# The output projection in two fp16 parts, three products each, and a reordering of ScalarE's work

## The diff under test

For batches 1 to 3 ScalarE writes O, times 16, as fp16 (`o_hi`), VectorE writes the rest as fp16 (`o_lo`), and only VectorE's instruction signals `o_done`, for which both the projection and the next use of the bank wait. The weights, times 64, are split in the same way in steps 4 to 7: GpSimd the high part, VectorE the low one. The projection takes hi x hi, hi x lo and lo x hi. Batch 0 stays in float32. ScalarE's tail phases of place "0" now come after the second copy of the transposed probabilities, those of place "a" ahead of the scan's decays, `copy_out(j, 0)` ahead of the first decays, and GpSimd's `skip(0)` after the first `scale_rows`. `res3` shares the memory of `resid`, and the parts of O that of `o_sb`.

```diff
+        wp_hi = sb("wp_hi", [P, NH, HID], F16)
+        wp_lo = sb("wp_lo", [P, NH, HID], F16)
-        res3 = sb("res3", [P, T // P, HID])
+        res3 = resid
+        o_16 = o_sb[:].rearrange("p h s -> p (h s)").bitcast(F16).rearrange("p (k h s) -> p k h s", k=2, h=QPG)
+        o_hi, o_lo = o_16[:, 0, :, :], o_16[:, 1, :, :]
...
# TensorE, project(i, pair)
+                if b and pair == 0:
+                    pe.wait_ge(wp_lo_done, g + 1)
                 for h in (2 * pair, 2 * pair + 1):
+                    if b:
+                        for a in range(2):
+                            acc = proj_ps[:, a * HID:(a + 1) * HID]
+                            hi, lo = o_hi[:, h, a * P:(a + 1) * P], o_lo[:, h, a * P:(a + 1) * P]
+                            pe.matmul(acc, hi, wp_hi[:, g * QPG + h, :], start=g == h == a == 0, stop=False,
+                                      skip_group_check=True)
+                            pe.matmul(acc, hi, wp_lo[:, g * QPG + h, :], start=False, stop=False, skip_group_check=True)
+                            m = pe.matmul(acc, lo, wp_hi[:, g * QPG + h, :], start=False,
+                                          stop=g == NKV - 1 and h == QPG - 1, skip_group_check=True)
+                        continue
...
# ScalarE, copy_out(i, pair)
+                if i < NKV:
+                    act.activation(o_sb[:, two, :].rearrange("p h s -> p (h s)"), o_ps, ACT.Copy).then_inc(o_done, 1)
+                else:
+                    act.activation(o_hi[:, two, :].rearrange("p h s -> p (h s)"), o_ps, ACT.Copy,
+                                   scale=O_SCALE).then_inc(o_hi_done, 1)
...
# ScalarE, the step
-                phases(tail_at(ACT_TAIL, s, "0"))
                 if s == 0:
                     dt_copy(0, 0)
                 if i < NG:
...
                     bottom_exp(i, 3)
                 if j >= 0:
                     pt_copy(j, 1)
+                phases(tail_at(ACT_TAIL, s, "0"))
...
                     pt_copy(j, 2)
+                if j >= 0:
+                    copy_out(j, 0)
+                phases(tail_at(ACT_TAIL, s, "a"))
                 if s == 1:
                     scan_decay(0)
                     scan_decay(1)
-                if j >= 0:
-                    copy_out(j, 0)
                 if s > 1 and 2 * s < TILES:
                     scan_decay(2 * s)
-                phases(tail_at(ACT_TAIL, s, "a"))
...
# VectorE
+            def o_low(i, pair):
+                two = slice(2 * pair, 2 * pair + 2)
+                dve.wait_ge(o_hi_done, 2 * (i - NKV) + pair + 1)
+                if i == NKV and pair == 0:
+                    dve.wait_ge(proj_done, 2 * NKV)
+                dve.scalar_tensor_tensor(out=o_lo[:, two, :].rearrange("p h s -> p (h s)"), in0=o_ps, scalar=O_SCALE,
+                                         in1=o_hi[:, two, :].rearrange("p h s -> p (h s)"), op0=ALU.mult,
+                                         op1=ALU.subtract).then_inc(o_done, 1)
+
+            def wp_low(g):
+                w = slice(g * QPG, (g + 1) * QPG)
+                dve.wait_ge(wp_hi_done, g + 1)
+                dve.scalar_tensor_tensor(out=wp_lo[:, w, :], in0=wp_f[:, w, :], scalar=W_SCALE, in1=wp_hi[:, w, :],
+                                         op0=ALU.mult, op1=ALU.subtract).then_inc(wp_lo_done, 1)
...
# VectorE, the step
                     row_max(i, 1)
                     row_max(i, 2)
+                if j - 1 >= NKV:
+                    o_low(j - 1, 1)
...
+                if j >= NKV and tail_at(DVE_TAIL, s, "a"):
+                    o_low(j, 0)
                 if i < NG:
                     invert_sums(i)
...
                 if s:
                     scan(t1)
+                if j >= NKV and not tail_at(DVE_TAIL, s, "a"):
+                    o_low(j, 0)
+                if s:
                     times_c(t1)
+                if 4 <= s < 8:
+                    wp_low(s - 4)
                 phases(tail_at(DVE_TAIL, s, "b"))
 
+            o_low(NG - 1, 1)
...
# GpSimd, the step
-            skip(0)
             for s in range(STEPS):
                 if s == 6:
                     skip(1)
+                if 4 <= s < 8:
+                    w = slice((s - 4) * QPG, (s - 3) * QPG)
+                    pool.tensor_scalar(wp_hi[:, w, :], wp_f[:, w, :], W_SCALE, 1.0, ALU.mult, ALU.mult).then_inc(wp_hi_done, 1)
                 if s:
                     accumulate(2 * s - 2)
                 if 0 < s < NG:
                     scale_rows(s)
+                if s == 1:
+                    skip(0)
```

More of the change, by code:

```diff
@@ L35 @@
 KV_OUT = 1.0 / W_SCALE
+O_SCALE = 16.0
+PROJ_OUT = 1.0 / (W_SCALE * O_SCALE)
 MASKED = -3.0e38
@@ L223, in decoder_kernel @@
         sig_step, z_done = sem("sig_step"), sem("z_done")
+        wp_hi_done, wp_lo_done, o_hi_done = sem("wp_hi_done"), sem("wp_lo_done"), sem("o_hi_done")
         last_top, last_mix = sem("last_top"), sem("last_mix")
@@ L674, in copy_out @@
                     act.wait_ge(proj_done, 2 * (i - 1) + pair + 1)
-                act.activation(o_sb[:, 2 * pair:2 * pair + 2, :].rearrange("p h s -> p (h s)"), o_ps,
-                               ACT.Copy).then_inc(o_done, 1)
+                two = slice(2 * pair, 2 * pair + 2)
[4 more added lines that the diff above has]
+                                   scale=O_SCALE).then_inc(o_hi_done, 1)
             def scan_decay(t):
@@ L986, in add_projection @@
                 r = resid[:, 2 * b:2 * b + 2, :].rearrange("p a n -> p (a n)")
-                dve.tensor_tensor(r, proj_ps, r, ALU.add).then_inc(proj_added, 1)
+                if b:
+                    dve.scalar_tensor_tensor(out=r, in0=proj_ps, scalar=PROJ_OUT, in1=r, op0=ALU.mult,
+                                             op1=ALU.add).then_inc(proj_added, 1)
+                else:
+                    dve.tensor_tensor(r, proj_ps, r, ALU.add).then_inc(proj_added, 1)
                 dve.wait_ge(proj_added, b + 1)
```

## The computation

```python
# block 1: attention, 16 heads of 128 in 4 key/value groups, causal
qkv = einsum('bsh,ph->bsp', x, weight_qkv)          # per group 4 q, 1 k, 1 v
attn = softmax(mask(q @ k.T / sqrt(128)))
out = (attn @ v).reshape(b, s, 16 * 128)            # O
x = layernorm(x + einsum('bse,he->bsh', out, weight_proj))
# block 2: selective scan over ctx (256 channels, 16 states), gated with x
state = state * exp(dt * A) + (dt * u) * B_t;  y = sum(state * C_t) + D * u
x = layernorm(x + y * silu(x))
# block 3: relu FFN and an expert weighted by the top two gate logits
x = layernorm(x + relu(x @ W_up.T) @ W_down.T + sum(softmax(top2)) * (x @ W_expert))
```

## The kernel as it stood

| stretch, us | PE | DVE | ACT | POOL |
|---|---|---|---|---|
| whole span, busy us | 292.3 | 252.8 | 227.7 | 158.8 |
| 94 to 112 (18 us) | 18.00 | 17.79 | 12.56 | 11.85 |
| 112 to 130 | 15.62 | 17.59 | 15.19 | 15.90 |
| 130 to 148 | 16.23 | 17.78 | 13.93 | 9.99 |
| 148 to 166 | 17.34 | 13.05 | 12.62 | 9.03 |
| 166 to 184 | 18.00 | 12.00 | 10.96 | 5.19 |
| 184 to 202 | 18.00 | 17.33 | 15.39 | 8.63 |

### Its profile

The page is one execution under the profiler, slowest core; times in us unless marked ns, Lnnn a source line. Parts: engine busy times, 40 slices in busy tenths (PEclk is TensorE's granted clock), DMA queues, the critical chain, the costliest instruction groups (busy, mean ns, idle before and its releaser), DMA issues. The chain is left out here.

```text
span 327.5 us, 5448 instructions
## 1 busy us (share of the span) xinstructions
PE 292.3 (89%) x1890; PEld 245.6 (75%) x1890; DVE 252.8 (77%) x318; ACT 227.7 (70%) x641; POOL 158.8 (48%) x184
## 2 busy tenths in 40 slices
PE   4996847999899997979999999899999996778993
PEld 3654727888789985868888989788889895667662
DVE  0493899949299999994939999949579999773744
ACT  2596865977877779595747897859577969472422
POOL 2177279473616798836260726381805354941200
PEclk9998997999999999999999999999999999799999
DMA  7989104584915325658190336482821555346001
GB/s 235 345 287 317 69 0 144 154 211 82 222 21 153 81 90 123 183 96 217 33 218 19 122 72 165 94 216 62 222 50 64 131 130 128 66 96 128 2 0 64
DMA packets 17722, 41.84 MB, mean 128 GB/s; under 512 B 3224, under 2 KB 8864, under 8 KB 17696
## 3 DMA queue, kind: packets, MB, share of 16 engines
q0 software_dynamic: 4032, 14.68, 24.7%
q1 hardware_dynamic: 13664, 26.82, 24.0%
HBM read 25.64 MB, written 1.18 MB: 82 GB/s over the span
## 5 line engine op out<-in xcount | busy, mean ns | idle before, releaser
L1230 POOL TENSOR_SCALAR e_sb<-e_sb,rsum 128x128 f32<-128x128 f32 (+1 forms) x128 | 111.2, 887 | 45.6 <-DVE rsum L920 45.6
L939 DVE TENSOR_TENSOR_SCAN wqkv_f<-wqkv_f 128x1024 f32<-128x1024 f32 x32 | 73.1, 2285 | 3.0 <-DMA y_sb<-wqkv_f 2.4
L427 PE MATMUL proj_ps<-wp_f,o_sb 128*128 128x256 f32 x256 | 61.7, 384 | 1.0 <-ACT o_sb L675 1.0
L1223 POOL DMA_DIRECT2D y_sb<-wqkv_f x28 | 23.3, 832 | 75.0 <-DVE wqkv_f L948 61.6
L691 ACT ACTIVATE wqkv_f<-dt,a_mat 128x255 f32<-128x255 f32 x128 | 53.9, 496 | 5.0 <-DVE wqkv_f L1120 2.9
L916 DVE TENSOR_REDUCE negmax<-s_ps 128x2 f32<-128x512 f32 (+1 forms) x48 | 31.5, 682 | 30.8 <-PE s_ps L379 29.5
L427 PEld LDWEIGHTS proj_ps<-wp_f,o_sb 128*128 128x128 f32 x256 | 46.9, 193 | 6.8 <-ACT o_sb L675 1.5
L675 ACT ACTIVATE o_sb<-o_ps 128x512 f32<-128x512 f32 x32 | 19.1, 596 | 40.6 <-PE o_ps L414 40.6
L413 PE MATMUL o_ps<-pt_sb,kv_sb 128*128 128x256 f32 x128 | 39.6, 392 | 6.2 <-ACT o_sb L675 4.9
L314 PE MATMUL w_ps<-xT_hi,wqkv_hi 128*128 128x256 f16 x150 | 41.0, 273 | 0.4 <-ACT q_sb L638 0.3
L401 PE MATMUL pt_ps<-ident,e_sb 128*128 128x128 f32 x192 | 32.3, 277 | 9.7 <-ACT pt_sb L669 9.7
(11 more groups left out here) (177 smaller groups left out, 521.5 us busy)
## 6 DMA issues: line engine op xcount, KB each, us to landing
y_sb<-wqkv_f POOLq DMA_DIRECT2D x28, 512.0 KB, 4.7
b_row<-bc_rows SPq DMA_DIRECT2D x16, 512.0 KB, 5.0
c_row<-bc_rows SPq DMA_DIRECT2D x16, 512.0 KB, 4.1
wp_f<-in_wpT SPq DMA_DIRECT2D x1, 2048.0 KB, 14.1
wqkv_f<-in_wqkvT SPq DMA_DIRECT2D x1, 1536.0 KB, 8.6
resid<-in_x SPq DMA_DIRECT2D x1, 1024.0 KB, 5.4
wqkv_f<-in_wqkvT SPq DMA_DIRECT2D x1, 768.0 KB, 7.4
xT_f<-in_xT SPq DMA_DIRECT2D x1, 768.0 KB, 15.5
```

The costliest lines, as they stand in the source:

```text
L427: m = pe.matmul(proj_ps[:, a * HID:(a + 1) * HID], o_sb[:, h, a * P:(a + 1) * P], wp_f[:, g * QPG + h, :], start=g == h == a == 0, stop=g ...
L939: dve.tensor_tensor_scan(h_st[:, t % 2, :], decay[:, t % 2, :], drive[:, t % 2, :], 0.0, ALU.mult, ALU.add).then_inc(scan_done, 1)
L1230: pool.tensor_scalar(e, e, rsum[:, i % 2, 2 * h + n:2 * h + n + 1], 1.0, ALU.mult, ALU.mult).then_inc(e_scaled, 1)
```

## Expected

TensorE was taken to bind in most stretches, VectorE in the others. Projection -7, order -4, VectorE's load +6.6 and hand-over +2.5 gave about -2 us, 326.4 us; with some hand-over hidden, 326.0 us likeliest, range 320.5 to 331.5.

## Timing with the edit

Change in run time: +1.5%.

The changed kernel took 333.75 us (median; 333.37 to 333.91), the kernel before 328.88 us over the runs taken beside it (328.11 to 329.74). The ratio is 1.0146, 95% interval 1.0115 to 1.0176: by that ratio slower by 4.8 us.

What follows compares the result with a forecast made beforehand.

Steps and rivals of the forecast that it cites:

- VectorE's load: Low parts of O and weights on VectorE, 16.3 and 4.9 us of work, were to add 6.6 us to the time.
- the reordering: ScalarE's tail phases behind the second copy of the transposed probabilities: about 4 us of TensorE's and VectorE's waits come back.
- TensorE's shorter projection: Twelve fp16 products for eight float32 pieces save 0.42 us a call, 10 us over 24 calls, about 7 counting.
- hand-over: O's bank comes free only after ScalarE and then VectorE: 2 us in the loop, 0.5 us in the tail.
- The price of the products: In a projection call, twelve fp16 products at 0.11 us each take 1.31 us, against 1.73 us for eight float32 pieces.
- About 7 us lie where TensorE binds: Of the 10 us that the projection saves on TensorE, about 7 us shorten the run.
- The price of VectorE's instructions: 24 low parts of O at 0.68 us, 16.3 us, and four of the weights at 1.23 us, 4.9 us.
- about 3.6 us come through: In steps 4 to 7, of 8.3 us added on VectorE, about 3.6 us lengthen the run.
- some 3 us more: The full steps of batches 1 and 2 pass on some 3 us of VectorE's added work.
- 4.7 us of VectorE's idle time: VectorE's waits for TensorE just behind steps 4 to 7, 1.2 and 3.5 us, were to absorb part of its added work.
- GpSimd's four weight conversions: The conversions of the weights on GpSimd fall where it waits for VectorE, so the sum has no term for them.
- The strongest way to the other side: Low parts wait in VectorE's queue holding O's bank; all 21 us less idle time count: about 333 us; slower overall 0.22.

## Afterwards

### Why the prediction was wrong

It forecast 326.0 us, 2.4 us faster than before, with a range that ended at 331.5 us; the kernel took 333.75 us. The sum had the right terms, but VectorE's load stood in it at about half its size, and TensorE's saving was put too high.

The main cause of the slowdown is VectorE's added work, placed in steps where VectorE had no idle time: with the low parts of O left out and the weight splits moved to steps in which VectorE waits, the kernel took 320.28 us, ratio 0.9699, against 1.0146 as given. That is 14.7 us for VectorE's part, where the sum had 6.6 + 2.5 = 9.1 us. Five kernels, each a step further than the one before it, give the terms: the reordering alone (ratio 0.9838); with it the fp16 projection, but no low part of O and the weights split in steps 2 and 3 (0.9699); the splits back in steps 4 to 7 (0.9822); VectorE with 24 stand-in instructions of the low parts' size that nobody waits for (1.0068); the changed kernel (1.0146). On a scale of 328.88 us, each difference good to 1.3 to 2.2 us:

| term | predicted, us | measured, us |
|---|---|---|
| the reordering | -4 | -5.3 |
| TensorE's shorter projection | -7 | -4.6 |
| VectorE's load: weights split in steps 4 to 7, not 2 and 3 | in the 6.6 below | +4.0 |
| VectorE's load: 24 low parts of O (by stand-ins) | +6.6 with the line above | +8.1 |
| hand-over: O's bank and the projection wait for VectorE's place in its queue | +2.5 | +2.6 |
| sum | -1.9 | +4.8 |

- The reordering, ScalarE's tail phases placed behind the copies that TensorE waits for: right in kind, 1.3 us too small. Alone it brought the kernel to 324.23 us, ratio 0.9838, and TensorE's waits for transposed probabilities fell from 9.7 to 1.6 us.
- The price of the products, twelve fp16 ones of 0.11 us for eight float32 pieces of 0.22 us: right. A call took 1.31 us in the changed kernel (117.15 to 118.46 us), and with the low part left out the steps in which TensorE binds were 0.8 us shorter than with the reordering alone. "About 7 us lie where TensorE binds" was too much: 4.6 us came through. With the weights split early, against the reordering alone, steps 6 and 7 gained nothing, steps 10 and 14 only 0.4 us, and step 11 lost 0.6 us; VectorE is busy for 17.50 of 17.85 us in step 6 even with the reordering alone.
- The price of VectorE's instructions: right, 20.9 us more busy time against 21.2 us forecast.
- The step that failed was how much of that load reaches the end: "about 3.6 us come through" in steps 4 to 7 and "some 3 us more" in the full steps of batches 1 and 2. Measured were 4.0 us for the weight splits and 8.1 us for the low parts of O, 12.1 us in place of 6.6. By step lengths (from one start of the scores on TensorE to the next), steps 5 to 7 grew by 4.3 us with the splits and by 1.7 us with the low parts' load, 6.0 us together; steps 8 to 14 grew by 4.1 us, nearly all of it in steps 10 and 14 (1.7 and 1.9 us) and step 11; and the stretch behind the start of step 15 grew by 2.5 us, where the sum had nothing for the load.
- Why steps 4 to 7 passed on more: I had set 4.7 us of VectorE's idle time behind them against the added work (3.5 us of it lie in step 8, 1.2 us at the end of step 7). TensorE needs results of VectorE within the full steps. In step 6 of the changed kernel (119.12 to 141.24 us) it stood 4.51 us for a low part that VectorE reached 7.8 us after ScalarE had copied the bank. This is not the low part's doing alone: with stand-ins that nobody waits for, TensorE stood 4.21 us in that step for a ScalarE copy that came behind VectorE's row maxima, and with no low part at all still 3.62 us; with the weight splits also gone from the step it stood 1.3 us. Whichever result TensorE asks for comes late when VectorE's queue is full, and VectorE's idle time later did not make it up.
- TensorE's half clock was not in the sum. Behind the 4.51 us wait in step 6 its granted clock was 0.50, that is 1.2 GHz, and the projection's twelve products took 2.53 us (128.48 to 131.01 us) instead of 1.31 us. Over the whole run the mean granted clock was 0.974, against 0.984 before. The rows of the changed kernel, windows of 2 us:

```profile
124.00:126.00 2.00, 0.00 (x0) 0.00 (x0) 2.00 (x3) 0.70 (x4) 2.00 (x3) 1.00 0.46 190
126.00:128.00 2.00, 0.00 (x0) 0.00 (x0) 2.00 (x4) 2.00 (x10) 2.00 (x4) 0.55 0.18 72
128.00:130.00 2.00, 1.52 (x8) 1.08 (x9) 2.00 (x2) 1.72 (x7) 2.00 (x2) 0.50 0.51 98
130.00:132.00 2.00, 2.00 (x10) 1.74 (x9) 1.97 (x2) 0.10 (x1) 2.00 (x2) 0.50 0.87 164
132.00:134.00 2.00, 2.00 (x14) 1.66 (x13) 2.00 (x2) 1.94 (x4) 2.00 (x3) 0.74 0.03 8
134.00:136.00 2.00, 2.00 (x20) 1.85 (x18) 1.76 (x4) 1.72 (x5) 0.58 (x1) 1.00 0.51 98
```

  The columns are the window, its length, the busy time (count) of PE, PEld, DVE, ACT and POOL, the granted clock, the DMA share and GB/s. PE is at zero for two windows, the clock falls to 0.50, and it is back at 1.00 in the last window, PE having been busy from 128.48 us on. The Trainium skill (TensorE: Matmul & The Clock Gate, "What's actually happening") says that the array's default state is the throttled one and that activity releases it. The trace agrees, with 0.50 behind the idle windows and 1.00 in the last one.
- The hand-over (O's bank and the projection wait for ScalarE and then VectorE), 2 us in the loop and 0.5 us in the tail, met the total of 2.6 us in part by luck. Against the kernel with stand-ins, steps 5 to 14 grew by 4.4 us with it, twice the forecast, and the stretch behind the start of step 15 became 4.3 us shorter. Of these two kernels only the one with stand-ins has a 6.17 us wait of VectorE for a DMA transfer there; no run isolates what that is worth. The last projection call waited 1.42 us for the low part, against 0.69 us for ScalarE's copy with the stand-ins, so the 0.5 us for the tail was near. The stand-ins also read two SBUF operands where the real instructions read one and one in PSUM. So 10.7 us for load and hand-over of the low parts are shown, and how they divide is not.
- GpSimd's four weight conversions were put at nothing, "where it waits for VectorE": right. They took 1.03 to 1.41 us each, and GpSimd waited 8.05, 1.96, 4.03 and 4.65 us for VectorE after them, so the 4.0 us above are not GpSimd's queue.
- The strongest way to the other side, that VectorE's load comes through nearly whole at about 333 us, is nearly what happened. It deserved more than the 0.22 that it shared with every other way to be slower. Its 333 us leave about 15.6 us for VectorE's part beside the sum's other terms (an estimate from 333 - 328.4 + 7 + 4); measured were 14.7 us, 12.1 of them as load.

Moving the weight splits alone into two steps in which VectorE waits for scores brought the changed kernel from ratio 1.0146 to 1.0004. That shows that the same instructions cost 4.7 us less in another place. It is still 1.7% slower than the reordering alone (0.9838): the low parts of O cost about 10 us (1.0004 against 0.9699), more than the 4.6 us that the shorter projection gives.

### What to carry to other kernels

Price added work by the step that it lands in, not by the engine's share of the whole span: VectorE was at 77% before, and 12 of 21 added us reached the end, most of them in steps that were full. Idle time behind a full step does not pay for work put into the full step when another engine waits for results within the step. When an operand's copy moves from one engine to two in a row, look at where the second stands in its queue; but first ask whether that engine has the time at all, since a better place in a full queue gained nothing here (ratio 1.0161 against 1.0146).

### What the runs showed of the hardware

GpSimd's row scaling took very different times for the same shapes. With the low part of O left out, its 128 instructions (half of them 128x128, half 128x256) had a median of 473 ns and a longest of 3385 ns:

```profile
L1282 POOL TENSOR_SCALAR e_sb<-e_sb,rsum x128: 363/473/3385, 28.0 to 287.8; 128x128 f32<-128x128 f32 x64, 128x256 f32<-128x256 f32 x64
```

and eight of them took 11.30 us on its timeline, while VectorE did mostly 128x1024 operations on SBUF back to back:

```profile
115.40 11.30 POOL L1282 TENSOR_SCALAR e_sb<-e_sb,rsum 128x128 f32<-128x128 f32 x8 [1.36 <-DVE rsum L943]
```

The Trainium skill (SBUF — State Buffer, "Who interferes with whom") says that a VectorE instruction with two SBUF inputs contends with a GpSimd instruction that reads SBUF. The trace agrees as far as it goes: these eight, 1.4 us each on average, ran beside such instructions. No run here took them apart, so this is argued and not shown.

It may show from the other side in step 6 of the changed kernel: the first 128x512 addition behind the scan tile took 2.19 us, against 0.68 us in the kernel before, while GpSimd finished its work on `u` (to 132.79 us) and did a weight conversion (132.76 to 133.79 us):

```profile
132.15 2.19 DVE L992 TENSOR_TENSOR y_sb<-y_sb 128x512 f32<-128x512 f32 x1
```

So the weights' high parts, which found GpSimd with time to spare, may still have cost VectorE something here; no run isolates it.
